# Decay differences, Relu, Exp and mask product of a scan slot as one operation of 1024 columns each

## The diff under test

Each of the four stages of M becomes one operation on all eight heads of the step: GpSimd's subtraction, ScalarE's Relu and Exp, and VectorE's product have 1024 columns, and the four M buffers of four heads become two buffers of eight, in the same memory. TensorE waits once for M instead of twice. On ScalarE the Exp stands where the second one stood, behind the B or C tile and the square; on VectorE the product stands where the second one stood, at the start of the next slot.

```diff
--- before.py
+++ after.py
@@ -250,11 +250,11 @@
 
 PE_SLOT = [("tile0", 0), ("tile", 0), ("off", 0), ("diag", 0), ("bc0", 0), ("bturn", 0), ("bc", 0), ("project0", -1), ("cb", 0),
            ("state", 0), ("project", -1), ("gate0", 1), ("gate", 1), ("turn", 0), ("hturn", 1)]
-ACT_SLOT = [("project", -2), ("split0", 0), ("split1", 0), ("turn", -1), ("gate", 0), ("hturn", 0), ("relu0", 1), ("relu1", 1),
-            ("tile", 0), ("bturn", 0), ("decay0", 1), ("bc", 0), ("square", -1), ("decay1", 1), ("silu", 0), ("bcsilu", 0)]
-DVE_SLOT = [("decay1", 0), ("split0", 0), ("hturn", 0), ("xdec", 0), ("project", -2), ("split1", 0), ("turn", -1), ("off", 0),
-            ("diag", 0), ("tile", 0), ("bc", 0), ("cb", 0), ("decay0", 1), ("state", 0)]
-POOL_SLOT = [("gate", -1), ("rms", -2), ("decay0", 1), ("decay1", 1), ("split0", 0), ("hturn", 0), ("carry", 0), ("split1", 0),
+ACT_SLOT = [("project", -2), ("split0", 0), ("split1", 0), ("turn", -1), ("gate", 0), ("hturn", 0), ("relu", 1),
+            ("tile", 0), ("bturn", 0), ("bc", 0), ("square", -1), ("decay", 1), ("silu", 0), ("bcsilu", 0)]
+DVE_SLOT = [("decay", 0), ("split0", 0), ("hturn", 0), ("xdec", 0), ("project", -2), ("split1", 0), ("turn", -1), ("off", 0),
+            ("diag", 0), ("tile", 0), ("bc", 0), ("cb", 0), ("state", 0)]
+POOL_SLOT = [("gate", -1), ("rms", -2), ("decay", 1), ("split0", 0), ("hturn", 0), ("carry", 0), ("split1", 0),
              ("off", 0)]
 SP_SLOT = [("begin", 0), ("load", 0), ("rows", 2)]
 
@@ -333,7 +333,7 @@
         xdec = S.sb("xdec", [P, HH, HP])
         yb = [S.sb(f"yb{i}", [P, HH, HP]) for i in range(4)]
         gh, gl = S.sb("gh", [P, CT, P], R), S.sb("gl", [P, CT, P], R)
-        M = [S.sb(f"M{i}", [P, 4, P]) for i in range(4)]
+        M = [S.sb(f"M{i}", [P, HH, P]) for i in range(2)]
         prev = S.sb("prev", [P, HH, HP])
         srow = [S.sb(f"srow{i}", [P, HH, P]) for i in range(2)]
         ssq, rms = S.sb("ssq", [P, 2, NT]), S.sb("rms", [P, NT])
@@ -504,7 +504,7 @@
                         sp.dma_start(raw[i % 2][:, :], D["scan_pieces"][bass.ds(g, 1), i - 2, :, :].rearrange("g p n -> (g p) n")
                                      ).then_inc(raw_full[i % 2], 16)
                 elif what == "rows":
-                    after(sp, diff_ready, g, 2 * STEPS, 2 * (i - 2) + 1)
+                    after(sp, diff_ready, g, STEPS, i - 2)
                     first = (2 * g + half_of(i)) * HH * P
                     sp.dma_start(srow[i % 2][:, :, :].rearrange("p j l -> p (j l)"),
                                  D["s_row"].rearrange("t h l -> t (h l)")[tile_of(i):tile_of(i) + 1, bass.ds(first, HH * P)]
@@ -580,13 +580,11 @@
                 elif what == "diag":
                     after(pe, y0_ready, g, STEPS, i - 1)
                     after(pe, xdt_ready, g, STEPS, i)
-                    for a in range(2):
-                        after(pe, m_ready, g, 2 * STEPS, 2 * i + a)
-                        for j in range(4):
-                            h = 4 * a + j
-                            for rows in (slice(0, HP), slice(HP, P)):
-                                done = pe.matmul(yd[rows, h * HP:(h + 1) * HP], M[(2 * i + a) % 4][:, j, rows], xdt[i % 2][:, h, :],
-                                                 start=True, stop=True)
+                    after(pe, m_ready, g, STEPS, i)
+                    for h in range(HH):
+                        for rows in (slice(0, HP), slice(HP, P)):
+                            done = pe.matmul(yd[rows, h * HP:(h + 1) * HP], M[i % 2][:, h, rows], xdt[i % 2][:, h, :],
+                                             start=True, stop=True)
                     done.then_inc(yd_ready, 1)
                 elif what == "state":
                     q, z = divmod(i, NZ)
@@ -669,14 +667,12 @@
                     after(act, skip_ready, g, STEPS, i - 2)
                     after(act, yadd_done, g, len(OFFS), among(OFFS, i - 2))
                     act.activation(flat(hst[i % 2][:, :, :]), tb[:, :], ACT.Copy).then_inc(hst_ready, 1)
-                elif what in ("relu0", "relu1"):
-                    n = 2 * i + int(what[-1])
-                    after(act, diff_ready, g, 2 * STEPS, n)
-                    act.activation(flat(M[n % 4][:, :, :]), flat(M[n % 4][:, :, :]), ACT.Relu).then_inc(e_relu, 1)
-                elif what in ("decay0", "decay1"):
-                    n = 2 * i + int(what[-1])
-                    after(act, e_relu, g, 2 * STEPS, n)
-                    act.activation(flat(M[n % 4][:, :, :]), flat(M[n % 4][:, :, :]), ACT.Exp, scale=-1.0).then_inc(e_ready, 1)
+                elif what == "relu":
+                    after(act, diff_ready, g, STEPS, i)
+                    act.activation(flat(M[i % 2][:, :, :]), flat(M[i % 2][:, :, :]), ACT.Relu).then_inc(e_relu, 1)
+                elif what == "decay":
+                    after(act, e_relu, g, STEPS, i)
+                    act.activation(flat(M[i % 2][:, :, :]), flat(M[i % 2][:, :, :]), ACT.Exp, scale=-1.0).then_inc(e_ready, 1)
                 elif what == "turn":
                     after(act, gb_ready, g, STEPS, i)
                     after(act, ob_ready, g, STEPS, i - 1)
@@ -722,7 +718,7 @@
                     taps(g, 2 * NB, i, bc_tile(i), proj_bank("bc0", i), cwbc[:, i % 2, :], bctaps_begun, bctap_done, bc_read)
                 elif what == "cb":
                     after(dve, cb_ready, g, NB, i)
-                    after(dve, m_ready, g, 2 * STEPS, 2 * (i + 3) * NZ - 1 - 2 * STEPS)
+                    after(dve, m_ready, g, STEPS, (i + 3) * NZ - 1 - STEPS)
                     dve.tensor_tensor(cbm[:, i, :, :], tb[:, :].rearrange("p (z l) -> p z l", l=P),
                                       K.tri[:, :].unsqueeze(1).broadcast_to([P, NZ, P]), ALU.mult).then_inc(cb_read, 1)
                 elif what == "hturn":
@@ -735,12 +731,11 @@
                     after(dve, ht_ready, g, STEPS, i)
                     after(dve, state_ready, g, len(STATES), STATES.index(i) - 1)
                     dve.tensor_tensor(xdec[:, :, :], heads(tb[:, :]), coef(half_of(i), DT_DECAY, tile_of(i)), ALU.mult).then_inc(xdec_ready, 1)
-                elif what in ("decay0", "decay1"):
-                    n = 2 * i + int(what[-1])
+                elif what == "decay":
                     b = (i // NZ) % 2
-                    after(dve, e_ready, g, 2 * STEPS, n)
+                    after(dve, e_ready, g, STEPS, i)
                     after(dve, cb_read, g, NB, b)
-                    dve.tensor_tensor(M[n % 4][:, :, :], M[n % 4][:, :, :], cbm[:, b, i % NZ, :].unsqueeze(1).broadcast_to([P, 4, P]),
+                    dve.tensor_tensor(M[i % 2][:, :, :], M[i % 2][:, :, :], cbm[:, b, i % NZ, :].unsqueeze(1).broadcast_to([P, HH, P]),
                                       ALU.mult).then_inc(m_ready, 1)
                 elif what == "off":
                     after(dve, off_ready, g, len(OFFS), OFFS.index(i))
@@ -789,15 +784,14 @@
                     after(pool, gb_ready, g, STEPS, i - 4)
                     after(pool, sq_ready, g, STEPS, i - 4)
                     pool.tensor_tensor(yb[i % 4][:, :, :], hst[i % 2][:, :, :], coef(half, SKIP, 0), ALU.mult).then_inc(skip_ready, 1)
-                elif what in ("decay0", "decay1"):
-                    a = int(what[-1])
-                    n, half = 2 * i + a, half_of(i)
+                elif what == "decay":
+                    half = half_of(i)
                     after(pool, row_full[i % 2], g, STEPS // 2, i // 2, 16)
                     after(pool, cf_full[half], g, 1, 0, 16)
                     after(pool, yd_ready, g, STEPS, i - 2)
-                    at = (SUM * NT + tile_of(i)) * HH + 4 * a
-                    pool.tensor_tensor(M[n % 4][:, :, :], srow[i % 2][:, 4 * a:4 * a + 4, :],
-                                       cf[half][:, at:at + 4].unsqueeze(2).broadcast_to([P, 4, P]), ALU.subtract).then_inc(diff_ready, 1)
+                    at = (SUM * NT + tile_of(i)) * HH
+                    pool.tensor_tensor(M[i % 2][:, :, :], srow[i % 2][:, :, :],
+                                       cf[half][:, at:at + HH].unsqueeze(2).broadcast_to([P, HH, P]), ALU.subtract).then_inc(diff_ready, 1)
                 elif what == "carry":
 
                     after(pool, state_read, g, len(STATES), STATES.index(i - 1))
```

## The computation

```python
hBC = silu(conv(proj[..., INTER:INTER + CONV_DIM]))           # hs, B and C
L = exp(_segsum(A_dt))                                        # (b, h, chunk, l, s): exp(S_l - S_s) for s <= l, else 0
Y_diag = einsum('bzlhn,bzshn,bhzls,bzshp->bzlhp', Cc, Bc, L, xch)
states = einsum('bzlhn,bhzl,bzlhp->bzhpn', Bc, decay_states, xch)
Y_off  = einsum('bzlhn,bzhpn,bhzl->bzlhp', Cc, prev, exp(A_cum))
Y = Y_diag + Y_off + hs * D
g = Y * silu(gate);  out = rms_norm(g) * norm_w;  out @ out_proj_w.T
```

## Where the time went without the edit

| | |
|---|---|
| median of 3 runs | 2960.04 us |
| profiled execution, its own time | 2959.57 us |
| its span | 2957.8 us |
| mean granted clock of TensorE, share of full | 0.982 |
| busy: PE / PEld | 2807.2 us (95%) / 2235.5 us (76%) |
| busy: DVE / ACT / POOL | 1880.9 (64%) / 1776.7 (60%) / 1301.8 us (44%) |

### Profiler output for the unedited kernel

One profiled execution on the slowest core, in us unless ns is written; L12 is line 12 of the kernel. 1 busy time (PEld: TensorE's weight loads), 2 busy tenths in 40 slices (PEclk: granted clock), 3 DMA queues, 4 the chain that ended last, 5 costly groups with the idle time before them and its releaser, 6 DMA issues. The chain is left out here.

```text
span 2957.8 us, 51106 instructions
## 1 busy us (share of the span) xinstructions
PE 2807.2 (95%) x16712; PEld 2235.5 (76%) x16712; DVE 1880.9 (64%) x3154; ACT 1776.7 (60%) x3137; POOL 1301.8 (44%) x1226
## 2 busy tenths in 40 slices
PE   3599999999999999999999978999999999999997
PEld 3377777777777777777777766888888888888875
DVE  4267867768778678687677755555555555555555
ACT  1388787787787777777877743444444434434433
POOL 0257666667576676666675753102120201112003
PEclk9799999999999999999999988999999999999999
DMA  1323122222122231222221211101010101001001
GB/s 70 110 74 103 67 79 76 80 70 85 62 96 72 67 111 60 82 73 82 75 86 66 70 44 36 37 29 44 14 50 14 50 14 43 29 28 37 20 15 47
DMA packets 65692, 175.20 MB, mean 59 GB/s; under 512 B 15536, under 2 KB 22064, under 8 KB 65456
## 3 DMA queue, kind: packets, MB, share of 16 engines
q1 hardware_dynamic: 65456, 172.32, 17.5%
HBM read 166.98 MB, written 5.31 MB: 58 GB/s over the span
## 5 line engine op out<-in xcount | busy, mean ns | idle before, releaser
L1510 ACT ACTIVATE probs<-a_s,nmax 128x128 f32<-128x128 f32 (+3 forms) x256 | 135.3, 529 | 383.7 <-DVE nmax L1545 383.5
L799 POOL TENSOR_TENSOR M<-srow,cf 128x512 f32<-128x512 f32 x256 | 297.9, 1184 | 87.8 <-DMA srow<-scratch_s_row 87.1
L707 DVE SCALAR_TENSOR_TENSOR hs<-pj,cw,hs 128x511 f32<-128x511 f32 (+2 forms) x384 | 286.2, 745 | 58.5 <-ACT hs L638 49.5
L791 POOL TENSOR_TENSOR yb<-hst,cf 128x512 f32<-128x512 f32 x128 | 154.6, 1207 | 270.8 <-ACT hst L671 247.9
L743 DVE TENSOR_TENSOR M<-M,cbm 128x512 f32<-128x512 f32 x256 | 258.6, 1020 | 9.4 <-issue 6.2
L73 PE MATMUL ob<-wo_h,gh 128*128 128x512 f32 x512 | 251.6, 491 | 10.0 <-DVE gl L764 4.3
L73 PE MATMUL pj<-xh,whs_h 128*128 128x512 f32 x512 | 213.9, 418 | 45.5 <-POOL whs_l L784 30.7
L1380 POOL TENSOR_TENSOR awo_l<-araw,awo_h 128x1024 fp32r<-128x1024 f32 x16 | 39.9, 2494 | 468.4 <-ACT awo_h L1376 468.4
L733 DVE TENSOR_TENSOR xdt<-tb,cf 128x512 f32<-128x512 f32 x128 | 88.4, 691 | 197.1 <-issue 143.4
L1551 DVE TENSOR_TENSOR pT_l<-a_t,pT_h 128x128 fp32r<-128x128 f32 (+3 forms) x256 | 124.4, 486 | 131.5 <-ACT pT_h L1517 131.5
L75 PE MATMUL pj<-xh,whs_l 128*128 128x512 f32 x512 | 203.4, 397 | 0.0
(11 more groups left out here) (270 smaller groups left out, 8356.4 us busy)
## 6 DMA issues: line engine op xcount, KB each, us to landing
srow<-scratch_s_row SPq DMA_DIRECT2D x128, 512.0 KB, 4.8
raw<-in_scan_pieces SPq DMA_DIRECT2D x96, 512.0 KB, 3.4
araw<-in_attention_pieces SPq DMA_DIRECT2D x64, 512.0 KB, 3.3
raw<-in_bc_pieces SPq DMA_DIRECT2D x16, 256.0 KB, 2.6
scratch_coef<-coef SPq DMA_DIRECT2D x1, 2624.0 KB, 9.0
cf<-scratch_coef SPq DMA_DIRECT2D x16, 164.0 KB, 4.2
x_raw<-in_xT SPq DMA_DIRECT2D x1, 2048.0 KB, 7.9
acc<-in_x SPq DMA_DIRECT2D x1, 2048.0 KB, 14.3
```

What stands on the lines that cost most here:

```text
L707: dve.scalar_tensor_tensor(out[:, shift:], bank[:, 0:SEQ - shift], w[:, 3 - shift:4 - shift], out[:, shift:], ALU.mult, ALU.add).then_inc( ...
L791: pool.tensor_tensor(yb[i % 4][:, :, :], hst[i % 2][:, :, :], coef(half, SKIP, 0), ALU.mult).then_inc(skip_ready, 1)
L799: pool.tensor_tensor(M[n % 4][:, :, :], srow[i % 2][:, 4 * a:4 * a + 4, :], cf[half][:, at:at + 4].unsqueeze(2).broadcast_to([P, 4, P]), A ...
L1510: act.activation(probs[i % NZ][:, :], sb_[i % 2][:, 0:width], ACT.Exp, bias=nmax[:, i:i + 1], accum_out=rsum[:, i:i + 1]).then_inc(s_read[ ...
```

## On the chip

Run time stayed within half a per cent, down by 0.14%.

The change takes the kernel from 2959.28 us (median of 20 runs, 2955.22 to 2961.95) to 2955.36 us (20 runs, 2949.99 to 2959.34): a ratio of 0.9986, 95% interval 0.998 to 0.9992, or 2.4 to 5.9 us less; the medians are 3.9 us apart (0.13%). The profiled execution took 2956.63 us, its span is 2954.4 us.

The account below looks back on a forecast made before the run. The prediction took TensorE to bound the scan, so work taken from other engines gains nothing; one wait fewer per slot gave 2960 us less about 2. It predicted 2958 us, range 2947 to 2972 us.

Parts of the forecast that it names:

- TensorE bounds the scan: In the scan TensorE is busy 297.0 to 299.3 us of each 300 us stretch; work taken from other engines moves nothing.
- ScalarE gains 0.15 us for each function and step: In a scan slot of about 12.5 us, merging ScalarE's Relus and Exps saves some 0.15 us per function, 0.3 us together.
- One wait fewer in the middle of the diagonal products: TensorE loses one semaphore wait per slot amid 32 diagonal matmuls: 0 to 0.03 us a slot, up to 4 us over 128.
- The sum: The forecast total for the whole kernel: 2960 us less about 2.
- In slots with a B or C tile the Exp comes roughly 2 us later: In four of 16 slots the Exp ends roughly 2 us later; about 2 us remain before the next diagonal product.
- The strongest way to slower: Slots with B or C tile and weight splits: TensorE waits 0.5 us in 32 slots, 2976 us; slower by over 0.2%: 0.24.
- no change that counts: Whole kernel: 2958 us predicted, with chance 0.52 of staying within 0.2%.
- the rival: Scan slots with B or C tile and weight splits lose 0.5 us in 32 slots, 2976 us; slower by over 0.2%: 0.24.

## Review

### Why the prediction held in its number and missed the main cause

**The main cause of the measured time is the place of a loop in ScalarE's program.** The attention layer, which the change does not touch, runs a loop of 310 ScalarE instructions. The change takes 96 instructions out of ScalarE's program ahead of it. Before, each of the six turns of the loop fetched instructions again in five pieces of 8192 bytes, ScalarE stood still for 2.40 to 2.68 us behind the branch, and TensorE lost 1.4 us a turn by it (133.33 us against 131.94); after, there was no fetch in the loop and the pause is 0.24 to 0.27 us. That is 8.3 us less over the attention loop (799.96 to 791.66 us). With 96 idle instructions put into the changed kernel's ScalarE program ahead of the loop, which move it back, it took 2964.99 us and the pause was 2.4 us again; with 32 idle instructions added to the kernel before, and its scan left as it was, it took 2947.51 us against 2958.81, with a pause of 0.27 us. The page "Runtime: NRT & Kernel Launch" of the Trainium skill, section "Instruction fetch mechanics", says that a taken branch to a target outside the pages at hand must fetch it by DMA before execution goes on. The trace agrees: 2.4 us, with the first fetch starting 0.9 us behind the branch.

**Against this stands a loss of 4.7 us in the scan.** In seven of the eight groups slot 1 is 0.5 us longer (3.6 us), and one slot 0 is 1.1 us longer. The single Exp stands behind the B tile, and its table load of 1.28 us is no longer hidden in the wait for that tile. By this ScalarE's high half of the output weights comes 1.9 us later against the diagonal product, and VectorE, which makes the low halves of those weights and then the low half of the gated output g, ends the latter 1.2 us later. TensorE's output projection needs it and had only 0.85 us to spare there. With the Exp moved ahead of the tile the slots were as short as before and the kernel took 2950.14 us. Both together give 8.3 - 4.7 = 3.6 us; measured were 3.9, with an interval of 2.4 to 5.9.

Point by point:

- *TensorE bounds the scan, and work taken from the others does not move it*: held. 128 products, 128 subtractions and 256 activations fewer left 14 of 16 slot periods equal within 0.01 us, but for one slot of one group, and no period became shorter by more than that outside slot 9, where the loop over the groups turns and which varies from one execution to the next.
- *ScalarE gains 0.15 us for each function and step, 0.3 us together*: of the right size. A Relu of 1024 columns takes 1.05 us where a pair took 1.16, an Exp 1.06 us where two took 1.25, so 0.10 and 0.19 us; all of ScalarE's busy time fell by 24.1 us, 0.19 us a step. It is worth nothing on the path.
- *One wait fewer in the middle of the diagonal products, up to 4 us in all, counted as 2*: missed. The slot periods are equal, so it is worth 0, and the gain that was measured is of another origin. The sum had no term at all for code outside the scan, where the 8.3 us came from; that is the step that failed.
- *In slots with a B or C tile the Exp comes roughly 2 us later, with about 2 us left ahead of the diagonal product*: the delay held, the room was underestimated. The weight split behind the Exp came 1.9 us later. M was ready at least 2.85 us ahead of the diagonal product in all 128 slots (2.76 us before the change), 4.13 us or more in slot 1, so TensorE never waited for it. What came late was elsewhere: the low half of g and, once, xdt, the other operand of the diagonal product, both behind the late weights.
- *The strongest way to slower: slots with such a tile and weight splits lose 0.5 us each, in 32 slots, as M comes too late*: the 0.5 us came about, but in seven slots and, with 1.1 us, in an eighth, not in 32, and not through M. That the size fits is chance. The other slots with a B or C tile have no such splits behind them, and their periods are unchanged.
- *The time, 2958 us in a range of 2947 to 2972, and no change that counts*: measured 2955.36 us, 0.13% less. That the number came out is luck: a gain of 8.3 us that the sum did not hold and a loss of 4.7 us, of which only the rival had something, partly cancel.

What stays open: the time from the start to the first diagonal product (140.5 to 143.7 us over five traces) and the turn of the scan's loop (slot 9, 12.1 to 14.6 us) vary from one execution to the next, as does the clock in the stretches outside the loops. From the attention loop to the end, for instance, 119.25 us passed before at a mean granted clock of 0.98 and 123.09 us after at 0.90. All this is larger than the 0.3 us that the account leaves, so the sum of 3.6 us is not confirmed to a microsecond by the measured 3.9. Whether merging with the Exp first gains anything over the kernel before at an equally good place of the loop was not compared directly. The two kernels closest to it took 2950.14 and 2947.51 us, and their 119 slot periods outside slot 9 add up to 1481.30 us each, without one slot at a lowered clock, which speaks against it.

### What to carry to other kernels

When a change removes or adds instructions ahead of a hardware loop, look at the loops behind it as well as at the code that changed: compare the pause behind each engine's branch and the packets of the instruction queues before believing that the change did it. A control that moves only the code (idle instructions where the engine waits anyway) separates the two, and a few of them can be worth more than the change. When two operations of ScalarE are merged, put the one that is left where its table load falls into a wait, not behind it.

### What the runs showed of the hardware

- A loop of 310 ScalarE instructions ran without any fetch when it began at instruction 889 or 1017 of its program, and fetched five pieces of 8192 bytes a turn when it began at 985. 889 and 1017 are both 121 past a multiple of 128, 985 is 89 past one. At which positions in between the behaviour changes was not tried.
- The pause behind a branch whose target had to be fetched is 2.38 to 2.68 us, otherwise 0.24 to 0.28 us in this loop. In the scan, whose ScalarE body has 433 instructions before and 369 after, it is 0.78 to 0.79 us and 0.44 to 0.60 us.
- On VectorE a mask product of 1024 columns takes 1.56 us (median, 1.21 to 2.20) where two of 512 took 2 x 0.92 us; on GpSimd a subtraction of 1024 columns takes 1.90 us (median) against 2 x 1.04.
